# GpSimd's weight job behind the next stack's parts in the attention of a first block

### Which function is being tuned?

```python
ada = silu(c) @ W_ada + b_ada
shift_msa, scale_msa, gate_msa, shift_mlp, scale_mlp, gate_mlp = split(ada, 6)
h = layernorm(x) * (1 + scale_msa) + shift_msa
q, k, v = split_heads(h @ W_qkv + b_qkv)          # 16 heads of 18
o = softmax(q * 18 ** -0.5 @ k.T) @ v             # 1024 x 1024 scores per head in block 0
x = x + gate_msa * (o @ W_proj + b_proj)
h = layernorm(x) * (1 + scale_mlp) + shift_mlp
x = x + gate_mlp * (gelu(h @ W_fc1 + b_fc1) @ W_fc2 + b_fc2)
```

### What was edited?

In turn p of the loop over pairs, GpSimd made the weight job number p - 1 last. It now makes job p - 2 there, between the split of the part that pair p + 2 needs and the split of the maxima of pair p + 1. The jobs thus run in turns 2 to 10 in place of 1 to 9. SyncE's order is unchanged.

```diff
                     for p in range(NPAIR):
                         if p + 2 in FIRST_PAIR:
                             split_part(FIRST_PAIR.index(p + 2))
+                        if 0 < p - FIRST_JOB <= NJ - QKV_JOBS:
+                            split_weights(0, QKV_JOBS + p - FIRST_JOB - 1, QKV_JOBS + p - FIRST_JOB)
                         if p + 1 < NPAIR:
                             split_maxima(p + 1)
                         if p:
                             split_attended(p - 1)
-                        if 0 <= p - FIRST_JOB < NJ - QKV_JOBS:
-                            split_weights(0, QKV_JOBS + p - FIRST_JOB, QKV_JOBS + p - FIRST_JOB + 1)
```

### What does the profiler show before the change?

How to read it: one execution, slowest core, us unless ns; L and a number is a source line. 1 busy time by engine, 2 the same in 40 slices (tenths; PEclk the granted TensorE clock), 3 DMA queues, 4 the chain that set the end, 5 groups by cost and what they waited for, 6 DMA issues and landing times.

```text
span 881.9 us, 16499 instructions
## 1 busy us (share of the span) xinstructions
PE 777.5 (88%) x6096; PEld 361.8 (41%) x6096; DVE 644.7 (73%) x1280; ACT 525.2 (60%) x731; POOL 279.9 (32%) x367
## 2 busy tenths in 40 slices
PE   1578989899997989898898999999979985999997
PEld 0244222222221222222235465566646664566565
DVE  4979798988886898988826855746687897764522
ACT  4444676777775776777785725635547734635631
POOL 4320111214563422011024337241223465341122
PEclk9998899999999999999999999999989996999999
DMA  7312000111112110000040010101676721000000
GB/s 219 88 37 70 12 28 28 29 48 30 36 32 59 38 30 20 22 21 21 2 111 2 11 54 30 28 13 50 158 173 167 184 61 28 8 15 14 27 27 28
DMA packets 52143, 45.35 MB, mean 51 GB/s; under 512 B 23914, under 2 KB 41252, under 8 KB 52071
## 3 DMA queue, kind: packets, MB, share of 16 engines
q1 hardware_dynamic: 47629, 36.35, 16.1%
q10 hardware_dynamic: 4442, 8.04, 2.8%
HBM read 27.66 MB, written 9.46 MB: 42 GB/s over the span
## 4 chain that ended last, share of the span: by engine, by line
PE 55%; DVE 25%; ACT 5%; issue 4%; POOL 4%; DMA 3%; SPq 2%; ACTq 1%; DVEq 0%; POOLq 0%
PE ps L1888 12%; DVE row_max L968 11%; PE ps L1755 10%; PE ps L1716 8%; PE ps L1867 7%; PE ps L1654 4%; PE ps L1743 3%; PE ps L1707 3%; DVE mlp_area L1123 2%; SPq L578 2%; PE ps L1672 2%; DVE probs L938 1%; DVE probs L942 1%; PE ps L1623 1%; ACT mlp_area L1519 1%
## 5 line engine op out<-in xcount | busy, mean ns | idle before, releaser
L968 DVE TENSOR_REDUCE row_max<-ps 128x1 f32<-128x512 f32 x512 | 320.9, 684 | 52.0 <-PE ps L1716 51.0
L1478 ACT ACTIVATE probs<-ps 128x1024 f32<-128x1024 f32 x256 | 249.1, 1018 | 57.9 <-PE ps L1743 57.2
L1716 PE MATMUL ps<-stack_area 54*128 54x512 f16 x512 | 144.7, 390 | 28.3 <-DVE row_max L968 20.1
L1755 PE MATMUL ps<-probs,mlp_area 128*32 128x512 f32 x1024 | 137.6, 609 | 0.0
L1743 PE MATMUL ps<-stack_area 56*128 56x512 f16 x512 | 111.1, 385 | 7.2 <-ACT probs L1478 7.2
L1888 PE MATMUL ps<-w_fc,mlp_area 128*128 128x288 f16 x864 | 109.4, 289 | 4.7 <-DVE mlp_area L1123 4.7
L1716 PEld LDWEIGHTS ps<-stack_area 54*128 54x128 f16 x512 | 35.6, 93 | 186.9 <-DVE row_max L968 172.1
L1867 PE MATMUL ps<-mlp_area,w_fc 128*128 128x512 f16 x504 | 110.8, 379 | 0.8 <-ACT mlp_area L1519 0.8
L1519 ACT ACTIVATE mlp_area<-ps 128x512 f32<-128x512 f32 x72 | 42.9, 595 | 97.9 <-PE ps L1867 95.4
L1888 PEld LDWEIGHTS ps<-w_fc,mlp_area 128*128 128x128 f16 x864 | 84.6, 99 | 28.3 <-DVE mlp_area L1123 3.9
L771 POOL TENSOR_SCALAR neg_scaled<-neg_max 128x16 f32<-128x16 f32 x16 | 4.0, 253 | 273.6 <-DVE neg_max L975 273.6
(11 more groups left out here) (174 smaller groups left out, 1072.3 us busy)
## 6 DMA issues: line engine op xcount, KB each, us to landing
stack_area<-tokens SPq DMA_DIRECT2D x124, 36.0 KB
qkv_rows<-part_area ACTq DMA_DIRECT2D x14, 252.0 KB
qkv_rows<-probs ACTq DMA_DIRECT2D x10, 252.0 KB
x_sb<-in_x SPq DMA_DIRECT2D x4, 576.0 KB, 7.5
w_raw<-in_L_cond_W_fc SPq DMA_DIRECT2D x4, 576.0 KB
tokens<-qkv_rows SPq DMA_DIRECT2D x64, 36.0 KB
v_sb<-qkv_rows SPq DMA_DIRECT2D x16, 144.0 KB
w_raw<-in_L_cond_fc_w SPq DMA_DIRECT2D x4, 576.0 KB
```

The source lines that it names most:

```text
L968: nc.vector.reduce_max(row_max[:, p % 2, t, j, half:half + 1], bank(bk), AX.X).then_inc(max_done, 1)
L1478: nc.scalar.activation(probs[:, n % 2, 2 * c:2 * c + 2, :].rearrange("p h n -> p (h n)"), ps[:, 2 + 2 * c:4 + 2 * c, :].rearrange("p b n - ...
L1716: nc.tensor.matmul(bank(bk), stacks[rows, p % RING, 0, t * P:(t + 1) * P], stacks[rows, p % RING, 1, half * 512:(half + 1) * 512], start=T ...
L1755: mm = nc.tensor.matmul(bank(6)[at:at + VW, :], v_pad[:, TB * (p // BPAIR) + n, 2 * (p % BPAIR) + j, :], probs[:, n % 2, 2 * c + j, :], st ...
```

### How long did it take before?

| what | before |
|---|---|
| time, median of 3 runs | 881.64 us |
| profiled execution, its span | 881.9 us |
| TensorE matmul busy | 777.5 us (88%) |
| VectorE busy | 644.7 us (73%) |
| ScalarE busy | 525.2 us (60%) |
| GpSimd busy | 279.9 us (32%) |
| row maxima on VectorE, line 968 | 320.9 us in 512, 684 ns each |
| scores for the maxima on TensorE, line 1716 | 144.7 us in 512, 28.3 us idle before them |

### What was predicted before the run?

In one gap of layer 0's attention, GpSimd's late parts delay the stack copies and stall TensorE. Taking that pair's loss back whole gives 881.64 - 4.26 = 877.4 us, range 874.0 to 880.5.

### What happened to the run time?

The kernel needs nearly the same time, 0.45% less.

| what | before | after |
|---|---|---|
| time, median of 13 runs each | 883.34 us | 878.58 us |
| ratio after to before, 95% interval | | 0.9955 (0.9937 to 0.9973) |
| span of the profiled execution | 881.9 us | 876.3 us |
| TensorE's wait for a stack copy in the attention of layer 0 | 3.63 us, once | none |
| longest distance between two pairs' maxima | 28.30 us | 24.80 us |

The kernel became 0.45% faster, by 4.0 us at 883.34 us; the interval holds 2.4 to 5.6 us. The ratio goes by the fast runs alone, without one run of 1435.45 us before, and is not the quotient of the two medians, which lie 4.76 us apart. GpSimd's busy time is 279.8 us against 279.9 us.

What follows compares the result with a forecast made beforehand.

Steps and rivals of the forecast that it cites:

- the move of a whole pair: GpSimd, attention of layer 0: each gap between maxima keeps the same work; only parts and job change places.
- only one gap has something to win: Layer 0 attention: one gap's late stack copies stall TensorE 3.63 us, and that goes; other gaps show no stall to win.
- the job is free in front of the maxima: GpSimd, that gap: job and parts end at 263.1 us either way, then it still waits 7.50 us for the maxima.
- The way to a slower kernel: GpSimd: late load, wait like 3.5 us, holds up maxima, stall kept: about 885 us; slower by over 1% had chance 0.03.
- the copies would land near 263 us: Stack copies, that gap: parts begin 10.8 us sooner, copies land about 7 us before TensorE asks at 269.95 us.
- the pair loses 4.26 us: Maxima across that gap: 28.30 us apart against 24.04 one pair earlier; the whole 4.26 us was to be won back.

### Why was the prediction right, and where a step was off?

The main cause of the gain is one stall that went away. Before, a weight job of 10 us on GpSimd (249.44 to 259.48 us) stood ahead of the split of the parts for pair 9; the stack copies made from these parts landed at 273.44 us, and TensorE, which had asked for them at 269.95, stood for 3.63 us. After, the parts ran first, the wait was gone, and the maxima around it came 23.55 us apart and not 28.30. With job and parts changed over in that turn alone the kernel took 877.59 us beside 882.71 us before (ratio 0.9949, interval 0.9933 to 0.9966); with the change in all turns but that one it took 881.82 us, a ratio of 1.000. With the old order kept and all jobs one turn later, so that a job of 6.7 us stood ahead of these parts, it took 877.37 us (0.9944). So the end of the parts counts, not their place.

Point by point:

- That the move of a whole pair is on GpSimd only a change of places between parts and job, inside each gap: right. The instructions and the busy time are the same, 279.8 us against 279.9 us.
- That only one gap has something to win: right, and shown by the two runs that split the change. Apart from this gap and the first distance, where nothing of the change runs yet, no distance between maxima moved by more than 0.01 us. With the change in every turn but that one, TensorE still waited 2.81 us.
- That the job is free in front of the maxima: right. GpSimd still waited 8.31 us for the maxima behind it, where 7.50 us was expected. The way to a slower kernel, a late load that holds up the maxima, did not come: GpSimd waited for no load in the attention after, where it had waited 3.5 and 0.8 us before. The load of the long wait was issued behind the late copies before, at 272.13 us, and at 263.13 us after.
- That the copies would land near 263 us: by an estimated 0.7 us too early. The parts ended when they were expected to; the step that failed took the copies' start to follow at once. SyncE takes its work in order and was still storing maxima, so the first copy was issued at 254.15 us, 1.2 us behind the parts, and the last at 262.39 us. With the 2.06 us that the last copy took to land before, that is an estimate of 264.5 us, or 263.7 us on the clock of the trace before, in which the maxima ahead of these parts stand 0.75 us earlier. It changed nothing, since TensorE began with them some 6 us later still, at 270.63 us.
- That the pair loses 4.26 us: mis-sized by half a microsecond. The term compared 28.30 us with the 24.04 us of the pair ahead, but this pair takes 23.55 us when nothing holds it up, as the kernel after and the two others without the stall show (23.55, 23.55 and 23.54 us). The term is 4.75 us: 3.63 us of wait, and 1.12 us behind it, where the granted clock was 0.50, its level of 1.2 GHz, for 3.4 us, and where eight matmuls with v took 1.93 us in place of 1.06.

The predicted ratio, 877.4 / 881.64 = 0.9952, lies inside the measured 0.9937 to 0.9973. How much of the 4.75 us reaches the end can't be told closer than that: the point of the full change says 4.0 us, that of the same cure in one turn alone 0.51% or 4.5 us, that of the jobs one turn later 0.56% or 4.9 us; the interval of 2.4 to 5.6 us holds the 4.26 us of the prediction as well as 4.75.

### What carries over to other kernels?

An engine that is 32% busy and mostly waits can still be at the head of the chain: ask which of its pieces releases a copy, and put that piece ahead of work that nobody waits for soon. A stall in one turn of sixteen is found in the list of waits by its longest entry, and in the distances between a marker that comes once a turn; the turn's own undisturbed length, not its neighbour's, is what the stall is measured against. Where twelve copies are issued one after the other, their issue belongs to the latency: here it took 8.95 us, and the landing of the last one 2.06 us.

### What did the runs show of the hardware?

- In the kernel before, the granted clock stayed at 1.00 (2.4 GHz) through a single wait of TensorE of 3.63 us, fell 0.4 us after the matmuls had begun again, and was 0.50 (1.2 GHz) for 3.4 us, with TensorE busy throughout; the pair lost 1.12 us beyond the wait. With the change in every turn but this one, the wait was 2.81 us, the clock fell 1.1 us after it and was 0.50 for 3.4 us as well; the matmuls with v took the same 1.93 us, and the pair lost 27.59 - 23.55 = 4.04 us, so 1.23 us beyond the wait.
- SyncE took about 0.74 us from the issue of one stack copy of 36 KB to the next; in the kernel before, issuing the twelve took from 263.14 to 272.09 us, and the last landed 2.06 us after its issue began.
